# Summing the scan states on TensorE three steps behind the scan in place of two

**Profiler page.** The page is one execution under the profiler, slowest core; times in us unless marked ns, Lnnn a source line. Parts: engine busy times, 40 slices in busy tenths (PEclk is TensorE's granted clock), DMA queues, the critical chain, the costliest instruction groups (busy, mean ns, idle before and its releaser), DMA issues. The chain is left out here.

```text
span 17470.4 us, 145820 instructions
## 1 busy us (share of the span) xinstructions
PE 13460.8 (77%) x45110; PEld 5717.1 (33%) x45110; DVE 13773.8 (79%) x16228; ACT 9138.4 (52%) x14169; POOL 10818.9 (62%) x6179
## 2 busy tenths in 40 slices
PE   6777777777777777877777777778777778777786
PEld 3333233333333332333333333323333333333332
DVE  4788877888777888778887778887788877888875
ACT  4455555555555555555555555555555555555553
POOL 3666655666656666556666566665566665666655
PEclk8888888888888888888888888888888888888887
DMA  1121111212111211112121112111121211122111
GB/s 52 61 68 64 63 63 55 70 62 70 62 61 61 69 63 64 63 55 69 63 68 63 62 60 68 64 64 63 56 69 63 69 62 61 60 69 64 62 63 48
DMA packets 393263, 1100.01 MB, mean 63 GB/s; under 512 B 59507, under 2 KB 116597, under 8 KB 392231
## 3 DMA queue, kind: packets, MB, share of 16 engines
q1 hardware_dynamic: 392361, 1089.18, 19.2%
HBM read 930.35 MB, written 46.33 MB: 56 GB/s over the span
## 5 line engine op out<-in xcount | busy, mean ns | idle before, releaser
L814 POOL TENSOR_TENSOR hs<-hs,cc 128x1024 f32<-128x1024 f32 x3072 | 7276.5, 2370 | 3336.8 <-DVE hs L801 3212.9
L760 PE MATMUL PY<-hs,ident 128*128 128x512 f32 x12288 | 7008.0, 700 | 638.0 <-POOL hs L814 528.7
L778 ACT ACTIVATE da<-dt,neg_a 128x512 f32<-128x512 f32 x6144 | 4077.9, 713 | 5363.9 <-DVE hs L801 4514.7
L760 PEld LDWEIGHTS PY<-hs,ident 128*128 128x128 f32 x12288 | 2650.5, 222 | 3606.1 <-issue 2564.8
L788 DVE TENSOR_TENSOR PD<-u,PBB 128x512 f32<-128x512 f32 x3072 | 2126.4, 692 | 1082.8 <-PE PBB L750 925.9
L750 PE MATMUL PBB<-bc_s,sel 96*128 96x512 bf16 x3072 | 1308.5, 428 | 1476.0 <-DVE hs L801 1268.0
L789 DVE TENSOR_TENSOR PBB<-u,PBB 128x512 f32<-128x512 f32 x3072 | 2114.4, 688 | 4.7 <-issue 4.4
L810 POOL COPY carry<-hs 128x2 f32<-128x2 f32 x1536 | 337.3, 220 | 2822.2 <-DVE hs L801 2822.1
L801 DVE TENSOR_TENSOR_SCAN hs<-da,carry,PD 128x512 f32<-128x512 f32 x1536 | 1956.1, 1273 | 2.9
L801 DVE TENSOR_TENSOR_SCAN hs<-da,carry,PBB 128x512 f32<-128x512 f32 x1536 | 1926.6, 1254 | 0.0
L801 DVE TENSOR_TENSOR_SCAN hs<-da,PD 128x512 f32<-128x512 f32 x1536 | 1860.0, 1211 | 7.8 <-ACT da L778 5.1
(11 more groups left out here) (214 smaller groups left out, 16642.2 us busy)
## 6 DMA issues: line engine op xcount, KB each, us to landing
cc<-c_rows SPq DMA_DIRECT2D x1536, 512.0 KB, 3.7
work<-f_rows SPq DMA_DIRECT2D x396, 256.0 KB, 4.0
work<-xp SPq DMA_DIRECT2D x396, 54.0 KB, 1.9
f_rows<-work SPq DMA_DIRECT2D x33, 416.0 KB
st<-xn SPq DMA_DIRECT2D x99, 128.0 KB, 2.4
x_back<-x_kept SPq DMA_DIRECT2D x33, 384.0 KB, 4.1
f_rows<-work SPq DMA_DIRECT2D x33, 384.0 KB
sq<-zc SPq DMA_DIRECT2D x396, 32.0 KB, 1.9
```

What stands on the lines that cost most here:

```text
L760: ins = nc.tensor.matmul(PY[:, t, :], ident[:], hs[:, n % NH, t, :], start=(s == 0), stop=(s == DS - 1))
L778: ins = nc.scalar.activation(da[:, n % NS, t, :], dt[:, t, half(hf)], ACT.Exp, scale=neg_a[:, t, s:s + 1])
L814: nc.gpsimd.tensor_tensor(hs[:, n % NH], hs[:, n % NH], cc[:, q % NC, n % PER].unsqueeze(1).broadcast_to([128, DT_T, HALF]), ALU.mult).the ...
```

**Starting point.**

| quantity | value |
| --- | --- |
| time, median of 3 runs | 17483.38 us (17481.4 to 17488.91) |
| profiled execution: its time, its span | 17472.17 us, 17470.4 us |
| TensorE matmul / weight load busy | 13460.8 us (77%) / 5717.1 us (33%) |
| VectorE busy | 13773.8 us (79%) |
| ScalarE busy | 9138.4 us (52%) |
| GpSimd busy | 10818.9 us (62%) |
| mean granted TensorE clock | 0.864 |

**Reference program.**

```python
def step(h, inp):
    dt_t, B_t, C_t, x_t = inp
    h = h * jnp.exp(dt_t[..., None] * A) + (dt_t * x_t)[..., None] * B_t[:, None, :]
    return (h, jnp.einsum('nds,ns->nd', h, C_t))
...
_, ys = jax.lax.scan(step, h0, (dt, Bs, Cs, xc))
y = ys.transpose(1, 0, 2) + xc * D
y = y * jax.nn.silu(z)
return y @ out_proj_W.T
```

**Patch.** The sum of a step's states is issued three steps behind the scan, except for the last one of each unit of 16, which is still issued two steps behind, directly after the next to last. The matmuls are the same in number and order of accumulation; the other lags are unchanged. In the step after that pair no sum is issued.

```diff
-        Y_LAG, SKIP_LAG, GATE_LAG, OUT_LAG, KEEP_LAG = 2, 3, 3, 4, 5
+        Y_LAG, SKIP_LAG, GATE_LAG, OUT_LAG, KEEP_LAG = 3, 3, 3, 4, 5
...
                 if n + BC_AHEAD < STEPS:
                     scan_pe_bc(pe, n + BC_AHEAD)
             else:
-                if 0 <= n - Y_LAG < STEPS:
-                    scan_pe_y(pe, n - Y_LAG)
+                for m in (n - Y_LAG, n - Y_LAG + 1):
+                    if 0 <= m < STEPS and (m % DS == DS - 1) == (m != n - Y_LAG):
+                        scan_pe_y(pe, m)
                 if unit_end(n, OUT_LAG) is not None:
                     scan_pe_out(pe, unit_end(n, OUT_LAG))
```

**Predicted.** VectorE was taken to set the pace of the 96 scan steps per image. Terms of +61, +35 and -38 us summed to +58 us, shaded to +42, giving 17525 us, range 17430 to 17590.

**Effect.** The edit cost 0.81% of the run time.

The changed kernel took 17620.56 us (median, 17608.47 to 17627.29) against 17482.39 us before: a ratio of 1.0081, with a 95% interval of 1.0068 to 1.0094. It is 0.81% slower, and above the predicted range. The two profiled executions have spans of 17615.2 and 17470.4 us, 144.8 us apart; their busy times hardly differ (VectorE 13787.2 us after).

The account below looks back on a forecast made before the run.

Parts of the forecast that it names:

- TensorE's vanished wait: TensorE's wait for GpSimd before sums, 528.7 us in all: hardly on the path, so removing it was counted as nothing.
- the unit's end in the Fourier stretch: Where VectorE already waits 2.37 us for the last sum: a second sum of 1.91 us comes on top, +61 us.
- the normalisation behind the first unit's end: Other layer's matmuls move behind the second sum; VectorE's normalisation, 0.1 us to spare, comes 1.1 us later, +35 us.
- the image's end: TensorE sums instead of idling 2.20 us and may keep its clock for the last two sums: perhaps 1.2 us, -38 us.
- the other unit ends: Unit ends besides the first, the Fourier stretch's and the image's: they wait for GpSimd and should stay even, no cost.
- any other step: Scan steps away from the places named in the prediction: no term was given for them, so nothing was counted.

**Why the prediction was wrong.**

The change made the kernel 0.81% slower (1.0068 to 1.0094), 17620.56 us where 17525 was predicted with a range up to 17590. The direction was right, the size too small. **The main cause lies at the ends of three of the six units of an image**, where moving the sums put one more sum ahead of what VectorE waits for or, at the second of them, left TensorE at a lower clock ahead of it: in the traces those three places take 0.99, 2.02 and 1.72 us longer, 4.73 us per image. The image's end gives 1.69 us back and all other steps together add 1.50 us, so that an image as a whole takes 4.54 us longer. Sending the sums of these three units two steps behind again brought the kernel from 0.81% down to 0.30% (1.0017 to 1.0042) above before. The step that made most of the miss is the second unit's end, where the granted clock fell and the prediction expected no loss (point 5).

1. *The prediction counted nothing for TensorE's vanished wait.* That was right. The wait for GpSimd ahead of the sums fell from 528.7 to 30.2 us, but TensorE then waited 1914.2 us in place of 1268.0 for VectorE ahead of its broadcasts, and VectorE's own wait for broadcasts rose from 925.9 to 1045.0 us.
2. *It put +61 us on the unit's end in the Fourier stretch.* Right: 1.72 us per image, 55 us, at a granted clock of 1.00. TensorE is behind there, and the sum put off until then is one more to be done before VectorE's skip. With the next to last sum alone put off, so that the same number of sums stands in that stretch, this step took its old 7.93 us; so the loss is the extra sum, not that two stand in a row.
3. *It put +35 us on the normalisation behind the first unit's end.* Right: 0.99 us per image, 32 us, again at a clock of 1.00. Every kernel with two sums in a row at that end shows it (5.71 to 5.76 us against 4.73), and no kernel without them.
4. *It put -38 us on the image's end.* Right in kind, larger in size: 1.69 us per image, 54 us. The last two sums, eight matmuls that had taken 5.40 us with the wait between them, took 1.98 us each in one image. Over thirty images VectorE's wait for the last sums fell by 1.09 us (7.40 to 6.31), near the 1.2 us expected; the rest is the projection behind them, 2.08 us on average where it had taken 2.70, which the prediction left out.
5. *It held that the other unit ends wait for GpSimd and stay even.* This step failed. At the second unit's end the step with the projection grew from 4.17 to 6.19 us, 65 us over 32 images. The prediction saw GpSimd's gate as what ends last; after the change TensorE ended 2.2 us later than the gate. The step in which no sum is issued left TensorE idle for half of its 3.56 us; the granted clock of the next step was 0.50 where it had been 0.97, and the other layer's matmuls and the sum ahead of the projection took 3.62 and 3.39 us in place of 1.92 and 1.88. In all nine profiles that clock was 0.50 to 0.61 where the step ahead had no sum and 0.97 to 1.00 where it had one, and with the first sum of a unit put back into that step the projection's step took 4.06 us. The two groups at their full-clock durations would have ended 3.2 us sooner (3.62 + 3.39 - 1.92 - 1.88), ahead of the gate. Single images show that it is the clock, and not the new order as such: with extra broadcasts ahead of the place and the order unchanged, the one image of thirty whose clock stayed at 1.00 took 4.07 us there and its projection waited 1.14 us for the gate, while the sixteen at 0.50 took 6.14 us; in the kernel before, three images of sixty met a clock of 0.60 there and took 5.53 to 5.54 us. The step without a sum is not all of it: in the two kernels that had it without two sums in a row just ahead of it, the clock was 0.61 and the projection's step only 0.42 to 0.45 us longer than before.
6. *It counted nothing for any other step.* This too failed, by about 48 us: the remaining steps add 1.50 us per image. Three steps in which TensorE is behind with other layers' work grew by 0.87, 1.42 and 1.53 us, and others gave part of it back. The first two follow the granted clock: the 0.87 us are nine images of thirty at a clock of 0.64 that took 9.4 us where the others, at 1.00, took 6.4, and over the thirty images the second step's duration and its clock have a correlation of -0.98. In a second profile of the kernel before, an image differed by 0.33 us from the first, so the 1.50 us are well above what one kernel's profiles differ by. What lowers the clock there no run shows.

The four terms that were named or missed at single places and the remainder add up: 55 + 32 - 54 + 65 + 48 = 146 us, against 145 in the profiles. The prediction's own sum of +58 us was shaded to +42 for no reason that the rows gave, which made the miss larger.

What stays open is the 0.30% that was left with three units in the old order. It lies at steps whose clock had fallen, some of them in units whose own order was the old one; putting half of the change alone into the kernel before cost even more, mostly at such steps: 1.25% with only the next to last sum of each unit a step later, 1.08% with only the first one a step later. A step without a sum did not lower the clock everywhere, nor did a lower clock cost the same everywhere. In the changed kernel the clock behind such a step also fell from 1.00 to 0.50 and 0.65 after the third and fourth units, where the steps that followed grew by only 0.22 and 0.09 us, and it stayed at 1.00 after the first and fifth. With only the next to last sums a step later, three steps directly behind one without a sum had their clock at 0.70 to 0.80 (0.90 to 1.00 before) and took 0.73 to 1.66 us longer. For the other steps with a lower clock the cause stays open.

The Trainium skill, in "TensorE: Matmul & The Clock Gate", Part 1, "What's actually happening", says of the engine's clock that "the default state is throttled, and activity releases the throttle". The traces here agree at the second unit's end: 0.50 to 0.61 behind the step without a sum, 0.97 to 1.00 behind the same step with one.

**What to carry to other kernels.**

When an in-order engine stops waiting in one place, look at which instruction it waits at next: here the idle time moved from ahead of the sums to ahead of the broadcasts and nobody else moved up. When work is put off, find the places where that engine is already the last to finish and count how many pieces of the work stand there before and after; that count gave the loss of the Fourier stretch to two tenths of a microsecond (1.9 expected, 1.72 measured). On TensorE a step left empty can cost time in the step behind it: read the granted clock there, see whether something waits for the matmuls that stand there, and price them at both clocks, as the rows show them (1.9 and 3.6 us for four fp32 matmuls here).

**What the runs showed of the hardware that was not expected.**

A single step without a sum, 1.79 us of TensorE work in 3.56 us with a longest pause of 1.76 us, was followed by a granted clock of 0.50. With six broadcasts in place of one in the steps ahead, in an image whose step just ahead had run at 1.00 with TensorE busy throughout, the step with 1.80 us of work was still followed by 0.50. It is not so each time: in that kernel sixteen images of thirty had a clock of 0.50 behind this step, thirteen 0.58 and one 1.00. And with the first sum put back, so that the step after it was the empty one, TensorE worked 0.97 of 3.56 us there, and the clock stayed at 1.00 in that step and the next in all thirty images. Taken over an execution the clock's course repeats: in two profiles of the kernel before, the ninth step of an image's scan took 6.47 us on average both times, and the step just ahead of the second unit's projection step had a clock of 0.97 and 0.99. In the six kernels that issue the same matmuls in another order the mean clock of the execution lay between 0.845 and 0.866, against 0.864 before, and none of them was faster.
